# Chained decoder kernel on one core: setup loads, context scaling, the row of ones and the order of score and value matmuls are rearranged

### What is the reference?

```python
for l in range(L):                                  # L = 4, H = 4 heads of 32
    x = x + _slstm_layer(_ln(x, ln1_w[l]), conv_w[l], conv_b[l], wi[l], wf[l], wz[l], wo[l], rker[l], ...)
    x = x + _ffn(_ln(x, ln2_w[l]), ff_up[l], ff_down[l])
...
q = (x @ Wq).reshape(B, Nq, h, dh)                  # 1024 queries, h = 16, dh = 64
k = (context @ Wk).reshape(B, Nk, h, dh)            # Nk = 6404
v = (context @ Wv).reshape(B, Nk, h, dh)
scores = jnp.einsum('bqhd,bkhd->bhqk', q, k) * scale
attn = jax.nn.softmax(scores, axis=-1)
out = jnp.einsum('bhqk,bkhd->bqhd', attn, v).reshape(B, Nq, h * dh) @ Wo + bo
...
out = out + jnp.where((final_e == e)[:, None], relu(tokens @ W1[e] + b1[e]) @ W2[e] + b2[e], 0.0)
```

### Which lines change?

In the setup, the gate weights go straight onto the diagonal of `nat` in 16 transfers instead of 4 transfers to a dense tile and 4 copies, and they are issued after the recurrent weights and not before them. The attention weights are issued before the waits on ScalarE, and the scaling of the context values is one ScalarE operation in the setup instead of nine in the loop. Two of five places of the merged weights' work in a chunk move (22 and 24 become 9 and 23). The row of ones no longer goes through DRAM; GpSimd writes it in the tail behind its second normalization. In each tile of the tail, the scores of three tiles ahead are issued after the value matmuls of the high part instead of before them.

```diff
 
 
-    PLACES = (3, 5, 6, 22, 24)
-    T_SCALE, T_SPLIT, SPLIT_TILES, T_QUERY = 16, 29, 6, 27
+    PLACES = (3, 5, 6, 9, 23)
+    T_SPLIT, SPLIT_TILES, T_QUERY = 29, 6, 27
 
     def __init__(self, at, chunks, chunk_steps):
...
         self.split = {c * chunk_steps + self.T_SPLIT: (c * self.SPLIT_TILES, min((c + 1) * self.SPLIT_TILES, at.KT))
                       for c in range(chunks) if c * self.SPLIT_TILES < at.KT}
-        self.scale = {s - self.T_SPLIT + self.T_SCALE: tiles for s, tiles in self.split.items()}
         self.query = {c * chunk_steps + self.T_QUERY: (2 * c, 2 * c + 2) for c in range(at.HEADS // 2)}
...
                 @block.sync
                 def _(sp):
-                    for g, name in enumerate(("wi", "wf", "wz", "wo")):
-                        sp.dma_start(dense[:, :, g, :], w[name].rearrange("l h o d -> (h o) l d")).then_inc(d_nat, 16)
+                    for c in range(3):
+                        sp.dma_start(rnat[c * Q:(c + 1) * Q, :, :, :],
+                                     w["rker"].rearrange("l h d g o -> d (l h) g o")).then_inc(d_rec, 16)
                     for dst, src in ((ln1_w[:, :], w["ln1_w"].rearrange("l d -> d l")),
                                      (conv_w[:, :, :], w["conv_w"].rearrange("l d k -> d l k"))):
                         sp.dma_start(dst, src, allow_slow_non_contiguous=True).then_inc(d_ln, 16)
-                    for c in range(3):
-                        sp.dma_start(rnat[c * Q:(c + 1) * Q, :, :, :],
-                                     w["rker"].rearrange("l h d g o -> d (l h) g o")).then_inc(d_rec, 16)
+                    sp.wait_ge(z_nat, 1)
+                    for g, name in enumerate(("wi", "wf", "wz", "wo")):
+                        for h in range(H):
+                            sp.dma_start(nat[h * Q:(h + 1) * Q, :, g, h * Q:(h + 1) * Q],
+                                         w[name][:, h, :, :].rearrange("l o d -> o l d")).then_inc(d_nat, 16)
                     loads = [
                         (ln2_w[:, :], w["ln2_w"].rearrange("l d -> d l")),
...
                     a.dma_start(ctx_f[0:at.LAST, KT - 1, 0:at.DC], ctx_in[full:at.NK, :]).then_inc(d_ctx, 16)
                     a.dma_start(ctx_f[:, 0:KT - 1, 0:at.DC], ctx_in[0:full, :].rearrange("(j p) d -> p j d", p=P)).then_inc(d_ctx, 16)
-                    nc.scalar.preload_act_table_set("exp_and_others")
-                    a.wait_ge(z_nat, 1)
-                    a.wait_ge(d_nat, 16 * 4)
-                    for h in range(H):
-                        ins = s.activation(nat[h * Q:(h + 1) * Q, :, :, h * Q:(h + 1) * Q], dense[h * Q:(h + 1) * Q, :, :, :], ACT.Copy)
-                    ins.then_inc(z_diag, 1)
-                    a.wait_ge(d_wk, 16)
-                    s.activation(at.wk_h[:, :], at.wk_sb[:, :], ACT.Copy).then_inc(wk_hi, 1)
                     for dst, src in ((at.wq_sb[:, :], wa["Wq"]), (at.wv_sb[:, :], wa["Wv"]),
                                      (at.wo_sb[:, :, :], wa["Wo"].rearrange("(h i) n -> i h n", i=at.DHEAD)),
                                      (at.post_w[:, :], wa["post_w"].unsqueeze(0).broadcast_to([P, D]))):
                         a.dma_start(dst, src).then_inc(d_att, 16)
+                    nc.scalar.preload_act_table_set("exp_and_others")
+                    a.wait_ge(d_wk, 16)
+                    s.activation(at.wk_h[:, :], at.wk_sb[:, :], ACT.Copy).then_inc(wk_hi, 1)
                     a.wait_ge(d_ctx, 32)
                     for j in range(0, KT, 4):
                         n = min(4, KT - j)
                         a.wait_ge(k_t, j // 4 + 1)
                         s.activation(at.keys_h[0:at.DC, j * P:(j + n) * P], KP[j // 4 % 4][0:at.DC, 0:n * P], ACT.Copy,
                                      scale=at.C_SCALE).then_inc(k_hi0, 1)
+                    s.activation(at.vals[:, :, 0:at.DC], ctx_f[:, :, 0:at.DC], ACT.Copy, scale=at.C_SCALE)
                     a.wait_ge(d_w, 16 * N_W)
                     for l in range(L):
...
                 @block.tensor
                 def _(pe):
-                    pe.wait_ge(z_diag, 1)
+                    pe.wait_ge(d_nat, 16 * 4 * H)
                     pe.wait_ge(z_sel, 1)
                     for l in range(L):
...
                                          k_hl[:, i % 2, part, 0:a1 - a0]).then_inc(d_keys[i % 2], 16)
 
-                    if by_head:
-                        sp.dma_start(ones_out, at.keys_h[at.DC:at.DC + 1, :]).then_inc(d_out, 16)
-                        sp.wait_ge(d_out, 16)
-                    first_out = 1 if by_head else 0
                     for p in range(count):
...
                         if plan and p in plan.load:
                             b = plan.load[p]
-                            sp.wait_ge(d_out, 16 * (first_out + p + 1))
+                            sp.wait_ge(d_out, 16 * (p + 1))
                             if b:
                                 sp.wait_ge(a_xa, b)
...
                             sp.dma_start(xa_out[b * P:(b + 1) * P, :], at.xn_a[:, :]).then_inc(d_xa, 16)
                     sp.wait_ge(d_xin, 32 * count)
-                    sp.wait_ge(d_out, 16 * (first_out + count))
+                    sp.wait_ge(d_out, 16 * count)
                     if by_head:
                         for i in range(2):
...
                                     s.activation(at.vo_w[:, h, :], MB[1][0:at.DC, 0:D], ACT.Copy,
                                                  scale=1.0 / at.C_SCALE).then_inc(w_kept, 1)
-                            if weights and n - 1 in weights.scale:
-                                j0, j1 = weights.scale[n - 1]
-                                s.activation(at.vals[:, j0:j1, 0:at.DC], at.vals[:, j0:j1, 0:at.DC], ACT.Copy,
-                                             scale=at.C_SCALE).then_inc(v_scaled, 1)
                             if weights and n - 1 in weights.split:
                                 j0, j1 = weights.split[n - 1]
-                                a.wait_ge(v_scaled, j0 // weights.SPLIT_TILES + 1)
                                 s.activation(at.vals_c[:, j0:j1, 0:at.DC], at.vals[:, j0:j1, 0:at.DC], ACT.Copy).then_inc(v_hi, 1)
                             if weights and n - 1 in weights.query:
...
                     "(j p) d -> p j d", p=P)).then_inc(d_blk, 16)
                 sp.dma_start(xo4[:, :, :], x[rows, :].rearrange("(j p) d -> p j d", p=P)).then_inc(d_blk, 16)
-                for b in range(2):
-                    sp.dma_start(k2[DHEAD:DHEAD + 1, b, :], ones_in).then_inc(k_one, 16)
                 load_keys(0)
                 load_hi(0)
...
                 four_scales(pool, 1)
                 four_scales(pool, 2)
+                pool.wait_ge(a_rs, 2)
+                pool.memset(k2[DHEAD:DHEAD + 1, :, :], at.M_ONE).then_inc(k_one, 1)
                 for t in range(TOTAL):
                     if t == (HEADS - 1) * KT + T_RS:
...
                     if not low_by_vector(t):
                         pool.wait_ge(p_done, t + 1)
+                        if t == 0:
+                            pool.wait_ge(k_one, 1)
                         if hi_by_vector(t):
                             pool.wait_ge(h_dve, hi_done(t))
...
                         pe.wait_ge(xp_read, use[("row", g)] + 1)
                         pe.wait_ge(d_k2[g % 2], 16 * (g // 2 + 1))
-                        pe.wait_ge(k_one, 32)
+                        pe.wait_ge(k_one, 1)
                     pe.matmul(SC[t % NS][0:k, :], kc[:, g % NK_, keys], qd[:, g % NK_, :], start=True, stop=False)
                     pe.matmul(SC[t % NS][0:k, :], k2[:, g % 2, keys], q2[:, g % NK_, :], start=False, stop=True).then_inc(s_done, 1)
...
                             mm = pe.transpose(XP[:, i * P:(i + 1) * P], ex.xb[:, i, :], at.identa[:, :])
                         mm.then_inc(xp_full, 1)
-                    if t + NS < TOTAL:
-                        scores(t + NS)
                     if hi_by_vector(t):
                         pe.wait_ge(h_dve, hi_done(t))
...
                         pe.matmul(OA[i // 2][:, (i % 2) * 256:(i % 2) * 256 + VC], ph[0:k, t % NP_, i * P:(i + 1) * P],
                                   at.vals_c[0:k, j, :], start=(j == 0 and i % 2 == 0), stop=False, skip_group_check=True)
+                    if t + NS < TOTAL:
+                        scores(t + NS)
                     if j >= LATE:
                         values_low(t - LATE)
```

More of the change, by code:

```diff
@@ L332, in after_store, with slstm_stage @@
         return [i for s, i in self.at_step.items() if s // chunk_steps == chunk and s % chunk_steps >= self.T_STORE]
-def slstm_stage(nc, x, w, ctx_in, wa, scratch_in, scratch_out, dims, at, first_row, xa_out, keys_out, ones_out):
+def slstm_stage(nc, x, w, ctx_in, wa, scratch_in, scratch_out, dims, at, first_row, xa_out, keys_out):
     S, D, L, H, K, UP = dims
@@ L443, in slstm_stage @@
             nat = sb2("nat", [P, L, 4, P])
-            dense = sb2("dense", [P, L, 4, Q])
```

(12 more changed lines are left out.)

### What does the profiler show before the change?

How to read it: one execution, slowest core, us unless ns; L and a number is a source line. 1 busy time by engine, 2 the same in 40 slices (tenths; PEclk the granted TensorE clock), 3 DMA queues, 4 the chain that set the end, 5 groups by cost and what they waited for, 6 DMA issues and landing times. The chain is left out here.

```text
span 4379.1 us, 103876 instructions
## 1 busy us (share of the span) xinstructions
PE 3756.0 (86%) x37640; PEld 2172.9 (50%) x37640; DVE 3519.7 (80%) x15928; ACT 2778.4 (63%) x8992; POOL 1036.2 (24%) x1218
## 2 busy tenths in 40 slices
PE   4666666459999999999999999999969999999997
PEld 3433334335445444544544544454426666666666
DVE  7777777688888888888888888888668787887875
ACT  4555555435666666666666666666717778877784
POOL 1000000000000000000000000000018888888883
PEclk6555555558999999999999999999969999999999
DMA  3111111000000000000000000000031221221100
GB/s 89 36 42 38 40 43 35 8 4 2 2 5 2 2 4 3 3 4 3 2 2 4 2 2 2 3 2 2 3 90 24 47 47 26 46 47 39 33 9 25
DMA packets 62974, 90.36 MB, mean 21 GB/s; under 512 B 11095, under 2 KB 58007, under 8 KB 59351
## 3 DMA queue, kind: packets, MB, share of 16 engines
q1 hardware_dynamic: 59282, 79.35, 7.3%
q10 hardware_dynamic: 3176, 4.36, 0.4%
HBM read 53.63 MB, written 28.83 MB: 19 GB/s over the span
## 5 line engine op out<-in xcount | busy, mean ns | idle before, releaser
L1214 PEld LDWEIGHTS G<-st,rec_w 128*128 128x128 f16 x19456 | 605.5, 99 | 961.3 <-DVE st L1385 926.5
L1214 PE MATMUL G<-st,rec_w 128*128 128x1 f16 x19456 | 683.0, 165 | 407.4 <-DVE st L1385 390.4
L1644 POOL TENSOR_TENSOR plt<-pft,pht 128x512 f16<-128x512 f32 x765 | 865.5, 1159 | 213.4 <-ACT pft L1639 110.5
L1166 PE MATMUL OA<-pf,vals 128*97 128x512 f32 (+1 forms) x1632 | 849.1, 601 | 0.6
L1089 ACT ACTIVATE st<-hb 32x16 f16<-32x16 f32 x1216 | 259.0, 213 | 703.0 <-DVE hb L1380 702.4
L130 DVE TENSOR_REDUCE mx<-MT 128x1 f32<-128x512 f32 (+1 forms) x832 | 531.7, 665 | 101.2 <-PE MT L1693 92.1
L1069 ACT ACTIVATE pf<-SC,ln_prob 128x512 f32<-128x512 f32 (+1 forms) x816 | 560.5, 687 | 20.6
L130 DVE TENSOR_REDUCE mx<-MB 128x1 f32<-128x512 f32 (+1 forms) x832 | 537.5, 660 | 37.7 <-PE MB L122 22.8
L1639 ACT ACTIVATE pft<-ST,ln_prob 128x512 f32<-128x512 f32 (+1 forms) x816 | 536.5, 684 | 36.0 <-PE ST L1715 30.9
L1637 ACT ACTIVATE pht<-ST,ln_prob 128x512 f16<-128x512 f32 x510 | 350.4, 687 | 241.8 <-PE ST L1715 235.7
L1080 ACT ACTIVATE tf<-G 32x16 f32<-32x16 f32 x1216 | 211.8, 174 | 384.6 <-PE G L1214 356.9
(11 more groups left out here) (354 smaller groups left out, 6774.2 us busy)
## 6 DMA issues: line engine op xcount, KB each, us to landing
kc<-scr_k SPq DMA_DIRECT2D x32, 816.0 KB, 13.1
scr_k<-k_hl SPq DMA_DIRECT2D x192, 128.0 KB, 1.7
k<-scr_k SPq DMA_DIRECT2D x16, 816.0 KB, 6.7
w<-in_L_ffn_W SPq DMA_DIRECT2D x16, 256.0 KB, 4.5
xin<-x SPq DMA_DIRECT2D x38, 48.0 KB, 1.8
scr_k<-k_hl SPq DMA_DIRECT2D x16, 96.0 KB, 1.6
rnat<-in_L_attn_rker SPq DMA_DIRECT2D x3, 256.0 KB, 13.8
up_w<-in_L_attn_ff_up SPq DMA_DIRECT2D x1, 672.0 KB
```

What stands on the lines that cost most here:

```text
L1166: pe.matmul(OA[0:at.DC + 1, :], at.vals[0:rows, i, :], pf[0:rows, tile % 2, :], start=(i == 0), stop=(i == KT - 1)).then_inc(pv_done, 1)
L1214: mm = pe.matmul(g[:, t, c:c + 1], rec_w[:, c, :], st[:, c:c + 1], start=False, stop=(c == C - 1), skip_group_check=True)
L1644: return eng.tensor_tensor(pl[0:k, t % NP_, :], pf[0:k, t % NP_, :], ph[0:k, t % NP_, :], ALU.subtract)
```

### How long did it take before?

| | |
|---|---|
| median of 3 executions | 4393.91 us (4380.87 to 4400.73) |
| profiled execution, its own time | 4380.87 us |
| its span in the profile | 4379.1 us |
| PE / DVE / ACT / POOL busy, share of the span | 86% / 80% / 63% / 24% |

### What happened to the run time?

Run time went up by 0.75%.

The changed kernel takes 4425.76 us in the median (4414.94 to 4432.75), the kernel before beside it 4392.04 us (4380.87 to 4400.73; five executions, the first three of them those ahead): ratio 1.0075, 95% interval 1.0055 to 1.0094, so 33.7 us longer (24 to 41). The profiled execution has a span of 4418.0 us against 4379.1 us, 38.9 us longer.

A forecast was written before the change was run, and what follows sets the result against it. It took setup (ScalarE and VectorE), the tail's serial start and its TensorE-bound tiles as what matters. 5.8 + 2 - 2 + 7.5 + 12.5 = 25.8 us more gave 4419 us, 0.6% slower, range 4397 to 4440 us.

The forecast's parts named there:

- four groups of terms: Whole kernel: setup 5.8 + 2 us, loop minus 2 us, tail start 7.5 us, tail tiles 12.5 us; sum 25.8 us.
- three causes: Setup work on the path, the memset at the tail's start, and scores issued later in the tail's tiles.
- the order of scores and value matmuls: Tail tiles: scores no longer fill the head-change wait, 15 times 0.43 is 6.5 us, plus 6 us less lead; 12.5 us.
- lost lead: Tail tiles: scores that come later in each tile leave ScalarE and GpSimd less lead, 6 us more.
- a GpSimd memset that shuts VectorE out: Tail start: 13056-element memset, about 11.3 us, holds VectorE's four normalizations while TensorE waits; at two in three, 7.5 us.
- the discount for doubt: Tail start: the memset's 11.3 us counted as 7.5 us, at two in three that the normalizations are shut out.
- the setup: Setup, where ScalarE and VectorE end together: 5.8 us for the scaling and 2 us for gate weights landing later.
- one scaling of 4896 columns: Setup, ScalarE before its last work: priced from 684 ns per 576-column piece, about 5.8 us, all on the path.
- the later gate weights: Setup: they land after the recurrent weights, but VectorE stood in a cast until 19.2 us anyway; only 2 us added.
- The loop: 2 us off: Loop: nine 0.68 us scaling pieces vanish, mostly hidden behind TensorE; minus 2 us.

### Why was the prediction right, and where a step was missed?

The forecast was 4419 us, 0.6% slower, from 25.8 us in four groups of terms. The time rose by 33.7 us (24 to 41), to 4425.76 us. All three causes that the forecast named are there. Every one of them, and the loop, came out dearer than its term, and one cost was missing from the sum: TensorE's clock.

- **Main cause: the order of scores and value matmuls.** In the tail, the changed kernel issues the scores of a later tile behind the value matmuls instead of ahead of them. At each of the 15 head changes the value matmuls wait for `o_n`, the VectorE step that empties the output banks of the finished head, and the scores now wait with them. The forecast was 12.5 us: 6.5 us because the two score matmuls (0.43 us) no longer fill that wait, and 6 us through lost lead in all tiles. With only the order changed, the stretch from the first to the last head's end took 982.3 us instead of 964.7 us, 17.6 us more, and the program 4398.17 us against 4379.47 us. With the scores put back ahead in only the first tile of each head, 4.1 us were left, so the head changes carry 13.5 us, 0.9 us each. The mechanism was right and its term was half the size.
- **What was missing: the clock.** The 13.5 us are 7.7 us in which TensorE stood longer and 5.8 us in which the same matmuls took longer. The first part is near the forecast's 6.5 us (TensorE's waits for `o_n` fell from 17.2 to 8.3 us). The second is the granted clock. With the scores behind the wait, TensorE stood 1.07 us at most head changes (1.85 us at the longest), before 0.53 us (0.98 us). Behind some of these waits the clock then fell to half (1.2 GHz) for some 3 us: behind four of 15 with only the order changed, behind three of 15 in each of three profiles that also have the new row of ones. It fell behind no head change in any of seven profiles that keep the scores ahead there, those with only the row of ones or only the setup changed among them. In the changed kernel the stretch grew by 16.2 us: 11.2 us standing, 5.0 us at lower clock. The forecast had no term for this. Why some head changes bring the drop and others don't stays open. ScalarE, too, got its scores later (at one head change it stood 1.38 us, before 0.23 us).
- **The lost lead** cost 4.1 us against a forecast of 6 us: 2.3 us standing, and 1.8 us longer matmuls, beside one drop of the clock in the last head.
- **Second: a GpSimd memset that shuts VectorE out.** The forecast saw that in the setup a 5.67 us memset held a small cast for 5.51 us, and gave two chances in three that the new memset, at 11.3 us, would do the same to four normalizations: 7.5 us. It did: they took 11.57 us instead of 1.11 us. The row of ones alone made 10.5 us (ratio 1.0024, 1.0015 to 1.0033). With the same memset begun beside the maxima, which read PSUM, the time was level (1.0005, 0.9996 to 1.0014). The missed 3 us are the discount for doubt. The Trainium skill, page "SBUF — State Buffer", section "SBUF: two separate sides", says that VectorE and GpSimd share one pair of ports as an exclusive lock, taken for a whole instruction by whichever starts first, and that VectorE wants it for operations in a two-port mode, or with two SBUF inputs against a GpSimd operation that reads SBUF. The traces agree as far as they go: the memset starts 0.06 us ahead, and the SBUF to SBUF operations beside its 10.97 us take 11.57 us; 13 reductions from PSUM take 8.18 us with it and without. The mode of a VectorE operation stands in no row.
- **Third: the setup.** The forecast was 7.8 us: 5.8 us for one scaling of 4896 columns, and 2 us for the later gate weights. The traces show 8.2 us (first matmul of the loop at 67.0, not 58.8 us): the scaling took 4.29 us and the gate weights came 3.9 us later. That the sum was so near is luck; both terms were off, against each other. The scaling was priced by pieces of 576 columns (684 ns, 1.19 ns a column). The same rows of the kernel before had a piece of 288 columns at 444 ns, so a column costs 0.83 ns and an operation 0.2 us besides, which gives 4.3 us for 4896 columns. The gate weights landed at 22.6 us, not in the shadow of VectorE's held cast, which ended at 19.2 us.
- **The loop: 2 us off were forecast, and nothing came.** Taking nine 0.68 us scalings out of ScalarE's steps, and moving two places, left the loop's first part as it was: from its first matmul to the first load of the attention blocks inside it took 815.9 us before and 816.2 us after (815.9 us in a second trace), all of it at half clock. In the kernel before, one such piece ended at 100.22 us, and the matmuls that ScalarE's next work needed ended at 100.18 us: it lay in TensorE's shadow.

What the setup's 8.2 us are worth in the total is less sure. A delay of 7.8 to 8.5 us stands in every trace of a changed setup, but with the setup changed alone the ratio was 1.0000 (0.9988 to 1.0012) on one chip and 1.0026 (1.0011 to 1.0042) on another, and the mean granted clock of the compared kernels differed, once for and once against the change. The second agrees with 8.2 us, the first does not quite. The loop's own length follows the clock. Take one less the granted clock, times the length, in windows of 5 us from 800 us after the loop's first matmul to its end: the sum is 129.7 us in the kernel before, whose loop took 3147.0 us. It is 133.1 us in the changed kernel (3149.9 us, the 2.9 us in the table), and 139.8 and 153.4 us in two profiles with the setup changed alone (3157.8 and 3167.4 us). Three of five profiles with a changed setup have such a longer loop, and none of six without; whether the later start brings this on stays open.

### What carries over to other kernels?

In TensorE's queue the matmuls that waited held the ready ones behind them (17.2 us of waits instead of 8.5 us), so put what is ready ahead of what may wait. Price a swap at the points where the wait is long (here one tile in 51 carried three quarters), and look at the granted clock behind the longer gap as well as at the work that no longer fills it: here the clock made 5.8 of 13.5 us. A long memset of one partition on GpSimd cost 10.5 us beside VectorE's SBUF to SBUF work and nothing beside its reductions from PSUM: place it there. Work moved from slack inside a loop into a serial setup delayed the loop's start in full, and what it freed in the loop was worth nothing here.

### What did the runs show of the hardware?

- GpSimd's memset of 13056 float16 elements on a single partition took 10.97 us, 0.84 ns an element; one of 2048 elements on 97 partitions took 1.81 us, 0.88 ns, and one of 2048 float32 elements on 128 partitions 1.80 us. In these rows the length along the partition sets the time, not the number of bytes.
- TensorE's clock fell to half for some 3 us behind a gap: with the order changed it was busy for 0.93 of 2 us at a head change (1.07 us of it one wait), ran half a microsecond at full clock, and then had a granted clock of 0.52 and 0.63 in the next two windows of 2 us. The same wait of 1.07 us brought no drop at most other head changes. With waits of 0.53 to 0.98 us (the kernel before) no drop was seen at 15 head changes, nor behind one wait of 1.31 us where the scores were back ahead.
- The same kernel took 4379.5, 4395.6 and 4387.3 us on three chips, with mean granted clocks of 0.8659, 0.8627 and 0.8649. The stretches behave differently: the tail's 964.7 us between first and last head repeated within 0.3 us in the kernels that left its order alone (965.0, 965.0, 964.8), with the clock at full speed,, while the loop took between 3142.6 and 3167.4 us in the profiled kernels of this study, longer as the granted clock dropped more (by the sum over windows of 5 us told above, 125.6 us in the shortest and 153.4 us in the longest). A change of 8 us in a program of this kind is read from such a stretch, not from the total.
